# A new order of exponentials, scores and turned tiles in two attention stages of a six-layer kernel

**Profile.** The page is one execution under the profiler, slowest core; times in us unless marked ns, Lnnn a source line. Parts: engine busy times, 40 slices in busy tenths (PEclk is TensorE's granted clock), DMA queues, the critical chain, the costliest instruction groups (busy, mean ns, idle before and its releaser), DMA issues.

```text
span 3449.2 us, 92562 instructions
## 1 busy us (share of the span) xinstructions
PE 3373.9 (98%) x29689; PEld 2488.3 (72%) x29698; DVE 2447.3 (71%) x7409; ACT 1962.8 (57%) x5935; POOL 1641.5 (48%) x3197
## 2 busy tenths in 40 slices
PE   9999999999899989999999999999999999999999
PEld 7888888888666767777777777777766656666555
DVE  6677777777777548888888888888877844444443
ACT  6777777777566547677676766776765411111111
POOL 5666666666565535555655555555545500000000
PEclk9999999999999999999999999999999999999999
DMA  3111111111212231111111111111126620000000
GB/s 102 52 55 54 53 55 52 57 52 54 64 49 69 80 109 46 44 45 43 43 46 41 48 46 41 45 46 42 47 74 146 176 71 18 21 18 21 19 21 9
DMA packets 280323, 187.59 MB, mean 54 GB/s; under 512 B 117165, under 2 KB 277125, under 8 KB 280213
## 3 DMA queue, kind: packets, MB, share of 16 engines
q1 hardware_dynamic: 279925, 185.75, 19.3%
q10 hardware_dynamic: 288, 0.40, 0.1%
HBM read 145.61 MB, written 36.21 MB: 53 GB/s over the span
## 4 chain that ended last, share of the span: by engine, by line
PE 49%; DVE 7%; ACT 3%; issue 2%; DMA 1%; SPq 0%; DVEq 0%; ACTq 0%; POOL 0%; POOLq 0%
PE bank_e L2545 13%; PE bank_e L2522 6%; PE b_ps_a L969 5%; PE a_ps_a L1011 4%; PE s_ps_a L976 4%; PE out_ps_a L1090 3%; PE c_ps_a L980 2%; ACT probs_a L1111 2%; DVE neg_max_a L1203 2%; PE a_ps_a L980 2%; PE b_ps_a L1023 2%; PE out_ps_a L1077 1%; PE m_ps_r L2140 1%; DVE qk_cos_a L1277 1%; ACT v_a L1121 1%
## 5 line engine op out<-in xcount | busy, mean ns | idle before, releaser
L1111 ACT ACTIVATE probs_a<-s_ps_a,neg_max_a 128x257 f32<-128x257 f32 x1024 | 474.8, 475 | 359.5 <-DVE neg_max_a L1203 359.5
L1154 POOL TENSOR_SCALAR probs_a<-probs_a,gated_a 128x256 f32<-128x256 f32 x1024 | 497.5, 504 | 285.4 <-DVE gated_a L1211 285.4
L1203 DVE TENSOR_REDUCE neg_max_a<-s_ps_a 128x1 f32<-128x257 f32 x1024 | 361.1, 415 | 0.0
L2571 ACT ACTIVATE gate_e<-bank_e 128x512 f32<-128x512 f32 x128 | 76.4, 597 | 493.1 <-PE bank_e L2545 493.0
L523 POOL TENSOR_SCALAR probs_i<-probs_i,inv_sum_i 128x256 f32<-128x256 f32 x512 | 242.7, 487 | 128.5 <-DVE inv_sum_i L687 123.9
L2688 DVE TENSOR_TENSOR hidden_e<-gate_e,bank_e 128x512 f32<-128x512 f32 x128 | 87.4, 688 | 292.5 <-PE bank_e L2545 290.9
L2503 POOL TENSOR_TENSOR inv_std_e<-var_eps_e,half_e 128x4 f32<-128x4 f32 x8 | 8.1, 1010 | 567.4 <-DVE var_eps_e L2585 567.4
L507 ACT ACTIVATE probs_i<-s_ps_i,neg_max_i 128x257 f32<-128x257 f32 x512 | 235.8, 473 | 68.9 <-DVE neg_max_i L758 67.1
L366 PE MATMUL a_ps_i<-w_k_i,ctx_t_i 128*128 128x256 f32 x1024 | 251.8, 389 | 5.4 <-issue 5.4
L1011 PE MATMUL a_ps_a<-w_v_a,ctx_t_a 128*128 128x256 f32 x1024 | 257.0, 394 | 0.0
L969 PE MATMUL b_ps_a<-ctx_t_a,w_qk_a 128*128 128x256 f32 x1016 | 253.3, 392 | 0.0
(11 more groups left out here) (365 smaller groups left out, 8050.5 us busy)
## 6 DMA issues: line engine op xcount, KB each, us to landing
ctx_t_i<-in_ctx_t SPq DMA_DIRECT2D x128, 256.0 KB, 2.7
ctx_t_a<-in_ctx_t SPq DMA_DIRECT2D x128, 256.0 KB, 2.7
mask_a<-in_L_xattn_mask SPq DMA_DIRECT2D x512, 4.0 KB, 1.6
v_bd_a<-v_self_a SPq DMA_DIRECT2D x512, 8.0 KB, 1.8
x_tok_i<-in_x SPq DMA_DIRECT2D x32, 128.0 KB, 2.0
x_res_i<-in_x SPq DMA_DIRECT2D x32, 128.0 KB, 2.4
x_after<-y_tok_i SPq DMA_DIRECT2D x32, 128.0 KB, 1.7
x_tok_d<-x_after SPq DMA_DIRECT2D x32, 128.0 KB, 2.3
```

The source lines that it names most:

```text
L1111: act.activation(probs[:, t, :], s_ps[:, g, 0:K], ACT.Exp, bias=neg_max[:, t:t + 1], accum_out=row_sum[:, t:t + 1]).then_inc(exp_done, 1)
L1154: pool.tensor_scalar(probs[:, t, 0:2 * P], probs[:, t, 0:2 * P], gated[:, t:t + 1], 1.0, ALU.mult, ALU.mult).then_inc(probs_ready, 1)
L1203: dve.tensor_reduce(neg_max[:, 4 * f + g:4 * f + g + 1], s_ps[:, g, 0:K], AX.X, ALU.max, negate=True).then_inc(max_ready, 1)
```

**Starting point.**

- time, median of 3 runs: 3450.74 us (3450.2 to 3451.61)
- profiled execution, its own time: 3451.2 us
- its span in the profile: 3449.2 us
- TensorE matmuls busy (PE): 3373.9 us, 98%
- TensorE weight loads (PEld, overlap PE): 2488.3 us, 72%
- VectorE (DVE): 2447.3 us, 71%
- ScalarE (ACT): 1962.8 us, 57%
- GpSimd (POOL): 1641.5 us, 48%
- mean granted TensorE clock: 0.994

**Computes.**

```python
# differential attention (second sublayer), 2 heads of 128, halves of 64, t = 32
q, k = rope(x @ wq.T), rope(x @ wk.T)
v = x @ wv.T
probs = softmax(einsum('bhtd,bhsd->bhts', q, k) / SCALING).reshape(b, H, 2, t, t)
diff = probs[:, :, 0] - lam * probs[:, :, 1]
attn = einsum('bhts,bhsd->bhtd', diff, v)
attn = attn * rsqrt(mean(attn * attn, -1) + EPS) * subln_weight
return attn.reshape(b, t, e) @ wout.T

# adapter attention (fourth sublayer), 32 heads of 8
q, k, v = x @ Wq, x @ Wk, x @ Wv                 # rope on q and k
w = softmax(q @ k.T * inv_sqrt_d + attention_mask)
out = w @ v                                      # 32 keys of the item itself
a_k, a_v = adapter @ Wk, adapter @ Wv            # 257 keys of the context
out = out + tanh(gate) * softmax(q @ a_k.T * inv_sqrt_d) @ a_v
return out @ Wo
```

**Patch.** In the adapter attention ScalarE runs the four exponentials of half 0 in a row and copies the values after them. TensorE does the scores of half 1 ahead of the last turned half of the item before (`turn(a_ps, 1, 1)`) and not behind it. In the differential attention x of two chunks ahead is turned right behind the output of two chunks back, ahead of the scores; both now lie in one bank of PSUM (`tx_ps`), v has a bank of its own, TensorE waits for that bank's copy of x before it writes it again, and ScalarE copies neither of the two before both are turned.

```diff
@@ adapter_attention, tensor
                 last.then_inc(self_full, 1)
+            if at.live(1):
+                pe.wait_ge(exp_done, at.count(1, T, 4))
+                scores(at, 1)
+            if at.live():
                 pe.wait_ge(turn_read[0][1], at.count(0))
                 pe.wait_ge(v_ready, at.count(1))
                 turn(a_ps, 1, 1)
-            if at.live(1):
-                pe.wait_ge(exp_done, at.count(1, T, 4))
-                scores(at, 1)
@@ adapter_attention, scalar
             if at.live(1):
-                exps(at, 0, range(0, 2))
+                exps(at, 0, range(4))
                 act.wait_ge(v_full, at.count(1))
                 act.activation(v[at.b(1) % 2][:, :, :], a_ps[:, :].rearrange("p (r d) -> p r d", r=2), ACT.Copy).then_inc(v_ready, 1)
-                exps(at, 0, range(2, 4))
@@ differential_attention
+    qk_ps, v_ps, tx_ps, av_ps = (pb(f"{n}_ps") for n in ("qk", "v", "tx", "av"))
     s_ps = pb("s_ps", (P, 2, 512))
-    qk_ps, vx_ps, qk_t_ps, av_ps, at_ps, y_ps = (pb(f"{n}_ps") for n in ("qk", "vx", "qk_t", "av", "at", "y"))
+    qk_t_ps, y_ps = (pb(f"{n}_ps") for n in ("qk_t", "y"))
+    at_ps, xt_ps = tx_ps[:, 0:D], tx_ps[:, D:2 * D]
@@ differential_attention, tensor
             if live(n - 2):
                 pe.wait_ge(attn_ready, n - 1)
                 ge(pe, at_ready, n - 2)
+                if live(n + 1):
+                    pe.wait_ge(xn_t_ready, n + 2)
                 for c in range(2):
                     last = pe.transpose(at_ps[:, c * P:c * P + P], attn[:, c, :], ident[:, :])
                 last.then_inc(at_full, 1)
+            if live(n + 2):
+                pe.wait_ge(xn_ready, n + 3)
+                ge(pe, xn_t_ready, n + 2)
+                for c in range(2):
+                    last = pe.transpose(xt_ps[:, c * P:c * P + P], xn[:, c * P:c * P + P], ident[:, :])
+                last.then_inc(x_full, 1)
             if live(n):
                 pe.wait_ge(qk_t_ready, n + 1)
...
-            if live(n + 2):
-                pe.wait_ge(xn_ready, n + 3)
-                ge(pe, v_ready, n + 2)
-                for c in range(2):
-                    last = pe.transpose(vx_ps[:, D + c * P:D + c * P + P], xn[:, c * P:c * P + P], ident[:, :])
-                last.then_inc(x_full, 1)
@@ differential_attention, scalar
             if live(n - 2):
                 act.wait_ge(at_full, n - 1)
-                act.activation(attn_t[:, :, :].rearrange("p c k -> p (c k)"), at_ps[:, 0:D], ACT.Copy).then_inc(at_ready, 1)
+                if live(n + 2):
+                    act.wait_ge(x_full, n + 3)
+                act.activation(attn_t[:, :, :].rearrange("p c k -> p (c k)"), at_ps, ACT.Copy).then_inc(at_ready, 1)
```

More of the change, by code:

```diff
@@ L1486, in tensor @@
                 for c in range(2):
-                    last = pe.matmul(vx_ps[:, 0:D], xn_t[:, c, :], w_v[:, c, :], start=c == 0, stop=c == 1)
+                    last = pe.matmul(v_ps[:, 0:D], xn_t[:, c, :], w_v[:, c, :], start=c == 0, stop=c == 1)
                 last.then_inc(v_full, 1)
@@ L1546, in scalar @@
                 act.wait_ge(v_full, n + 2)
-                act.activation(v[(n + 1) % 3][:, :], vx_ps[:, 0:D], ACT.Copy).then_inc(v_ready, 1)
+                act.activation(v[(n + 1) % 3][:, :], v_ps[:, 0:D], ACT.Copy).then_inc(v_ready, 1)
             if n == 0:
@@ L1552, in scalar @@
                 act.wait_ge(at_full, n - 1)
-                act.activation(attn_t[:, :, :].rearrange("p c k -> p (c k)"), at_ps[:, 0:D], ACT.Copy).then_inc(at_ready, 1)
+                if live(n + 2):
+                    act.wait_ge(x_full, n + 3)
+                act.activation(attn_t[:, :, :].rearrange("p c k -> p (c k)"), at_ps, ACT.Copy).then_inc(at_ready, 1)
             if live(n + 2):
                 act.wait_ge(x_full, n + 3)
-                act.activation(xn_t[:, :, :].rearrange("p c k -> p (c k)"), vx_ps[:, D:2 * D], ACT.Copy).then_inc(xn_t_ready, 1)
+                act.activation(xn_t[:, :, :].rearrange("p c k -> p (c k)"), xt_ps, ACT.Copy).then_inc(xn_t_ready, 1)
             if live(n):
```

**Predicted.** The prediction took TensorE to bound both touched stages. With zero from the cross attention and 4.5 us saved in the differential attention, 3450.7 - 4.5 gave about 3446 us, range 3439 to 3452 us.

**Outcome.** New time over old: 0.9953, so close to no change.

The changed kernel takes 3435.57 us (median of 5 runs, 3432.96 to 3437.95) against 3451.61 us (3450.2 to 3452.38) of the kernel before: 16 us less, ratio 0.9953, 95% interval 0.9943 to 0.9964. That is faster than the whole of the predicted range.

What follows compares the result with a forecast made beforehand.

Steps and rivals of the forecast that it cites:

- 4.5 us gained in the differential attention: Differential attention: turning x beside the turned output saves 0.12 us a period, up to 0.17; 32 periods give 4 to 5 us.
- nothing in the adapter attention: Adapter (cross) attention: no matmul, copy or exponential is removed; the part was put at zero, within 3 us.
- The bound: TensorE bounds both touched stages: busy 1235.05 of 1245.00 us in cross attention, 155.51 of 160.00 us in differential attention.
- the same groups run in another order: Cross attention, slots other than the one with the wait: TensorE's groups are only reordered, counted as no gain.
- The wait for the exponentials: Cross attention: second scores wait for the fourth exponential, 0.19 us idle before; it stays at 0.2 to 0.35 us, one slot of four.
- the sooner exponentials against the sooner scores: Cross attention: exponentials end some 0.45 us sooner, but TensorE reaches the second scores sooner by about as much.
- x lengthening a series: Differential attention: x takes 0.34 us standing alone; beside the turned output its two transposes cost about 0.22 us.
- if scores hand over to the product as they did to x: Differential attention: condition that the hand-over from scores costs the same before the product; then a period saves 0.12 us, up to 0.17.
- The way to the slower side: Cross attention: 64 slots at 0.2 us more give 13 us less the 4 gained, 3460 us; slower by over 0.2% had chance 0.09.

**Why the prediction was wrong.**

I forecast 3446 us with a range of 3439 to 3452 us, from 4.5 us gained in the differential attention and nothing in the adapter attention. Measured were 3435.57 us, against 3451.61 us of the kernel before: 9.4 us came from the adapter attention's stage and 6.8 us from the differential attention's. A gain of over 0.2% had a chance of 0.30; it was 0.47%.

**The main cause of the outcome** is that TensorE's hand-over from matmuls on parts of the array to full-array matmuls costs time that the profile books as busy, and both edits move cheaper work into that place or take full-array work out of it. (The scores are small matmuls on 32 rows of the array each; the keys and the transposes use all of it.) In the adapter attention the next keys follow a turned half, four transposes, instead of the scores; their mean per matmul falls from 392 to 379 ns and their group from 1.83 to 1.73 us, and the turned half, which now follows the scores, takes 0.05 us more: 0.045 us a slot are left, 6 us of the 9.4. In the differential attention no full-array work stands between the scores and the product any more, which is the whole of its 0.25 us a period by the starts. For the adapter attention a run shows it: adding a transpose between the scores and the keys to the kernel before, with nothing removed, shortened the keys by the same 0.10 us and cost the kernel 4 us where its own work in a running series, 0.109 us in each of some 126 slots, would be 14. Both edits of the adapter attention alone took the kernel from 3452.19 to 3440.43 us, the differential edits alone to 3444.9 us.

The Trainium skill, "TensorE: Matmul & The Clock Gate", section "Part 3: Packing small matmuls — row/col tiling", says that a weight load overlaps running matmuls only where its row group is another. The trace agrees behind the scores, where the four row groups are all in use and the full load starts no sooner than its own matmul; it does not agree among full-array matmuls: the keys' loads run about 0.21 us ahead of their own matmuls, while the matmul before still runs. The same page, section "LDWEIGHTS (loading the stationary operand)", gives columns / 1.2 ns, an estimate of 107 ns for 128 columns; behind the scores the second keys matmul starts 0.104 us later than it does elsewhere. A transpose's load has 128 columns too, and there it is only 0.055 us, so the trace agrees for the keys alone.

**The bound was right, the reading of it was not.** The prediction said that TensorE bounds both stages and that a new order pays only by ending an idle stretch or by a cheaper hand-over. It then looked for idle stretches in the adapter attention, found one of 0.19 us, and put the rest at zero because "the same groups run in another order". That step failed: it gave every order of the same groups the same price. From the start of the item's own turned probabilities, ahead of the second scores, to the start of the half turned behind the keys, a slot in which nothing waits took 3.278 us before and 3.233 us after with the same groups: 0.045 us a slot, 0.18 us a chunk, 6 us over 32 chunks. The trace of before could have shown it: the keys' eight matmuls, behind the scores, took 1.83 us, while four of the same shape (L1036), behind full-array matmuls, took 0.86 us, and twice that is 1.73. Of that trace:

```profile
2325.17 1.03 PE L1036 MATMUL b_ps_a<-w_v_a,xn_t_a 128*128 128x256 f32 x4
2326.04 0.38 PE L1041 MATMUL b_ps_a<-const_a,xn_a 128*128 128x128 f32 x2
```

**The wait for the exponentials** was forecast at 0.2 to 0.35 us in one slot of four, the one that turns the chunk's queries and keys (b = 2), about as before. It came to 0.28 us after, against 0.33 us before, 0.04 us of them ahead of the turned half; the profile still counts 6.7 us of it against 7.0. This step held. But the prediction took it for the only regular wait, and the slot b = 0 had one too, which the timeline does not show as idle:

```profile
2336.89 0.60 PE L980 MATMUL a_ps_a<-const_a,probs_a 128*128 128x128 f32 x4
2337.54 0.77 PE L976 MATMUL s_ps_a<-k_t_a,q_bd_a 32*128 32x289 f32 x8
```

Its second scores started 0.646 us behind the turned half and not 0.530 us, as in the slots b = 1 and b = 3, so 0.12 us; after the change it is 0.07 us, and TensorE no longer waits there behind the keys, 0.05 us more. In b = 2 the gain of the order was lost again: the turned half behind the keys starts 1.827 us after them and not 1.729 us, 0.145 us behind the end of GpSimd's last scaled tile, the same distance as in the slots b = 0 and b = 2 before. From the chunk's turned queries and keys to that turned half it is 4.50 us before and 4.49 us after, so other engines set the pace of this stretch. That it is GpSimd is read from the timeline and was not tried. Per chunk: 0.18 us from the hand-over, 0.09 us from b = 0, 0.03 us lost in the waits of b = 2, and 0.02 us at the ends of slots, together 0.257 us, or 8.2 us over 32 chunks, of the 9.4 us by which the stage shrank. The rest is no more than the scatter: with the adapter attention left as it was and the differential one changed, the adapter stage took 1300.0 us against 1301.7.

**The two adapter edits need each other.** The prediction rightly weighed the sooner exponentials against the sooner scores. With TensorE's new order alone, the scores waited 39.4 us for exponentials and the kernel took 3468.8 us against 3452.19; with the exponentials in a row alone, the turned half waited 44.3 us for v and the kernel took 3489.32 us.

**The differential attention** was forecast at 0.12 to 0.17 us a period, with the gain in turning x beside the output. The mechanism was right as far as it went and its size short: the period fell from 5.62 to 5.38 us, 0.24 us. About 0.12 us is what was forecast, x lengthening a series by 0.22 us instead of standing alone for 0.34 us. The term that was mis-sized is the hand-over behind the scores: "if scores hand over to the product as they did to x", 0.42 us. It measured 0.285 us, and scores and product both work on parts of the array where x is turned on all of it. This split is read from starts; no run separated it. The edits of the differential attention alone gave the same period. The stage shrank by 6.8 us, and VectorE, which got the scores later, did not become the limit: from 945 to 1105 us it still waited for them 29 times, 13.0 us in all against 19.0 us before.

**The way to the slower side** was that the second scores wait 0.3 us in two slots of four and the late turned half holds up ScalarE's copies. In the slot b = 0 the wait fell instead, from 0.12 to 0.07 us, and in the slots b = 1 and b = 3 no group of TensorE behind the late turned half started later than before, counted from the keys.

**What to carry to other kernels.**

Where TensorE is the limit, read the distance from start to start of each group in both neighbourhoods in which it occurs: the same eight matmuls took 1.83 us behind matmuls on row groups and 1.73 us behind full-array transposes. Try putting groups that work on parts of the array next to each other, and where a full-array group must follow one, try the cheapest there: here a transpose paid 0.055 us and a keys matmul 0.10 us. Before moving a wait, count for each kind of slot who arrives last; the new order of TensorE saved 0.045 us a slot, and without its partner on ScalarE it cost the kernel 17 us.

**What the runs showed of the hardware.**

- A full-array weight load behind matmuls on all four row groups did not start before its own first matmul (2308.69 us for both in the lines above), and the second matmul started later than in a running series: by 0.10 us with 128x256 float32 matmuls and by 0.055 us with 128x128 transposes. Behind full-array matmuls a load started 0.11 us ahead of the first keys matmul, and the group took 0.10 us less.
- From the start of 32 small matmuls on 64x32 parts to the start of the next group it was 0.285 us to 16 matmuls on 32x32 parts, and 0.417 us to full-array transposes.
- A wait of TensorE of about 0.1 us can be missing from the timeline: the second scores of the slot b = 0 started 0.116 us late, and their line carries no idle time.
